# Starting the output projection inside the attention of a gated cross-attention block

**Trace summary.** How to read it: one execution, slowest core, us unless ns; L and a number is a source line. 1 busy time by engine, 2 the same in 40 slices (tenths; PEclk the granted TensorE clock), 3 DMA queues, 4 the chain that set the end, 5 groups by cost and what they waited for, 6 DMA issues and landing times. The chain is left out here.

```text
span 3077.1 us, 50977 instructions
## 1 busy us (share of the span) xinstructions
PE 2964.0 (96%) x14950; PEld 1784.3 (58%) x14950; DVE 2148.1 (70%) x3149; ACT 1631.7 (53%) x2968; POOL 1837.3 (60%) x887
## 2 busy tenths in 40 slices
PE   8999979999999999999999999999969799999999
PEld 6888754444444444444444444444436577777777
DVE  5555557777777777777777777777646787777775
ACT  3222226666666666666666666666621344444443
POOL 4655638888888888888888888888853000000000
PEclk9999979999999999999999999999989899999999
DMA  6666752222222212221222222122168200000000
GB/s 206 227 223 229 230 183 58 47 62 62 50 53 62 61 44 60 62 58 45 62 62 53 51 62 61 47 58 62 24 177 267 109 28 28 28 22 20 22 20 28
DMA packets 144977, 255.26 MB, mean 83 GB/s; under 512 B 22066, under 2 KB 63090, under 8 KB 137716
## 3 DMA queue, kind: packets, MB, share of 16 engines
q1 hardware_dynamic: 144884, 254.13, 29.2%
HBM read 162.32 MB, written 91.23 MB: 82 GB/s over the span
## 5 line engine op out<-in xcount | busy, mean ns | idle before, releaser
L844 DVE TENSOR_REDUCE at_half_max<-ps 128x1 f32<-128x1024 f32 x1024 | 1216.6, 1220 | 463.3 <-PE ps L672 457.6
L791 ACT ACTIVATE at_probT<-ps 128x512 f32<-128x512 f32 x2048 | 1058.0, 603 | 455.2 <-PE ps L691 455.1
L584 POOL TENSOR_TENSOR at_gp_sum<-at_gp_sum,at_probT 128x1024 f32<-128x1024 f32 x512 | 1218.0, 2379 | 42.3
L672 PE MATMUL ps<-k_stack,q_stack 96*128 96x512 f32 x2048 | 706.5, 427 | 14.4 <-issue 11.9
L691 PE MATMUL ps<-q_stack,k_stack 98*128 98x512 f32 x2048 | 656.6, 402 | 2.1 <-ACT at_probT L791 2.1
L672 PEld LDWEIGHTS ps<-k_stack,q_stack 96*128 96x128 f32 x2048 | 349.5, 191 | 490.9 <-issue 324.0
L725 PE MATMUL ps<-at_probT,v_head 128*32 128x512 f32 x4096 | 492.5, 598 | 0.9 <-ACT at_probT L791 0.9
L691 PEld LDWEIGHTS ps<-q_stack,k_stack 98*128 98x128 f32 x2048 | 385.0, 188 | 175.8 <-ACT at_probT L791 106.4
L579 POOL TENSOR_TENSOR at_gp_sum<-at_probT 128x1024 f32<-128x1024 f32 x128 | 306.2, 2392 | 267.0 <-ACT at_probT L791 267.0
L1396 POOL TENSOR_TENSOR x_keep<-x_keep,b_half 128x2048 f32<-128x2048 f32 x8 | 37.5, 4686 | 555.2 <-DVE x_keep L1419 555.2
L1449 DVE SCALAR_TENSOR_TENSOR ff_acc<-ps,s_t,ff_acc 128x512 f32<-128x512 f32 x384 | 288.1, 750 | 20.6 <-DVE ff_acc L1449 0.9
(11 more groups left out here) (171 smaller groups left out, 3444.0 us busy)
## 6 DMA issues: line engine op xcount, KB each, us to landing
k_stack<-kT_hi SPq DMA_DIRECT2D x128, 256.0 KB, 4.9
kT_hi<-pi_out_hi SPq DMA_DIRECT2D x16, 1024.0 KB, 4.4
kT_lo<-pi_out_lo SPq DMA_DIRECT2D x16, 1024.0 KB, 6.7
v_heads<-pi_v_out SPq DMA_DIRECT2D x16, 1024.0 KB, 10.4
q_stack<-qT_hi SPq DMA_DIRECT2D x128, 128.0 KB, 3.4
k_stack<-kT_lo SPq DMA_DIRECT2D x64, 256.0 KB, 4.2
v_head<-v_heads SPq DMA_DIRECT2D x64, 256.0 KB, 5.1
pi_c_in<-in_ctx_dram SPq DMA_DIRECT2D x16, 768.0 KB, 9.9
```

Source lines behind the costliest of these rows:

```text
L584: pool.tensor_tensor(gp_sum[lane % 2][:, :, :], gp_sum[lane % 2][:, :, :], pairs[:, 2 * i + 2:2 * i + 4, :], ALU.add).then_inc(gp_added, 1)
L672: mm = pe.matmul(ps[:, n, :], q_stack[buf][0:PARTS, rows], k_stack[buf][0:PARTS, BANK * n:BANK * (n + 1)], start=True, stop=True)
L791: act.activation(probT[lane % 2][:, kv, :], src, ACT.Exp).then_inc(exp_done, 1)
L844: dve.tensor_reduce(dst, src, AX_X, ALU.max).then_inc(max_done, 1)
```

**Starting point.**

- time, median of 3 runs: 3081.51 us (3080.73 to 3082.74)
- the profiled execution: 3078.93 us, span 3077.1 us
- busy: TensorE, VectorE, ScalarE, GpSimd: 96%, 70%, 53%, 60%
- granted TensorE clock over the span: 0.98

**Computes.**

```python
def attention(query, key_value, ...):
    attn = jnp.einsum('bhqd,bhkd->bhqk', q, k) * scale
    attn = jax.nn.softmax(jnp.clip(attn, -CLAMP, CLAMP), axis=-1)
    x = jnp.einsum('bhqk,bhkd->bqhd', attn, v).reshape(B, Nq, Cq)
    return x @ Wo + bo
x = x + jnp.tanh(g_xattn[0]) * attention(layernorm(x), ctx_768, ...)
x = x + jnp.tanh(g_ffn[0]) * feed_forward(x, ...)   # layernorm, fc1, silu, fc2, residual
```

**Patch.** Wo is loaded and split at the start of the attention. The bias is built there too, as two nonzero rows of a tile of 128 rows, and is multiplied by a full tile of ones. The inverse sums of the first three batches are made by VectorE in the last score steps. Chunk 0 is loaded, multiplied and split by VectorE during the last steps of the attention, and its 48 matmuls and 4 bias matmuls stand in steps 516 to 519, in the PSUM banks of the scores. Chunk 1 is loaded into the space of a probability tile that is no longer read, and split by VectorE, before the block ends. `project_out` begins with the matmuls of chunk 1 and the loads of chunks 2 and 3; its own sums are laid out over 128 partitions instead of 32.

```diff
-        early_sums = [t[0:EARLY * HALVES, :] for t in (clipped[:, 0:BANK], clipped[:, BANK:2 * BANK], ones_wide)]
+        INVERT, PROJECT = STEPS - 2 * QT, STEPS + 4
+        early = T["early"]
+        out_in = [(H["k_stack"][1], H["k_stack"][2]), (T["oT_in1"], T["inverse1"])]
+        bias_raw, bias_lo = (clipped[0:2, BANK * i:BANK * (i + 1)] for i in range(2))
+        def first_outputs(half, which):
+            if half == 0:
+                return out_in[0][which][:, :].bitcast(F32).rearrange("p (k n) -> p k n", n=BANK)
+            return out_in[1][which][:, :, :]
...
+            pool.wait_ge(wo_split, 1)
+            pool.tensor_tensor(T["w_lo"][:, :, :], T["wo_raw"][:, :, :], T["w_hi"][:, :, :].bitcast(F32),
+                               ALU.subtract).then_inc(wo_split, 1)
             run_steps(pool, step, UNITS, BODY, first=1)
...
+                    if isinstance(n, int) and n == N_HEADS - 1:
+                        load_early_sums()
                     need(sp, tile_done, HALVES * KVT * (n - BUFS + 1))
...
                 if (n := at(base, slot, 2, BUFS, N_HEADS)) is not None:
                     lay_out_maxima(n, (slot - 2) % BUFS, 1)
+                    if isinstance(n, int) and n == N_HEADS - 1:
+                        sp.dma_start(bias_raw, bo.partition_broadcast(2)).then_inc(bias_in, 16)
+                        sp.wait_ge(tile_done, HALVES * KVT * (N_HEADS - 1))
+                        load_inverse(0)
...
-                        if last and half == 0:
-                            load_early_sums()
                         if last and half == 1:
-                            sp.wait_ge(inverted, 3)
-                            sp.dma_start(inv_d[0:EARLY, :].rearrange("h (a n) -> (h a) n", n=BANK), early_sums[0]) \
-                                .then_inc(sums_in, 16)
+                            sp.wait_ge(fold_done, UNITS - 1)
+                            load_outputs(1)
+                            load_inverse(1)
                         sp.wait_ge(gather_done, HALVES * n + half + 1)
                         cols = slice(BANK * half, BANK * (half + 1))
...
                 if (n := at(base, slot, 1, BUFS, N_HEADS)) is not None:
                     lay_out_maxima(n, (slot - 1) % BUFS, 0)
+                    if isinstance(n, int) and n == N_HEADS - 1:
+                        sp.wait_ge(inverted, 5)
+                        sp.dma_start(by_partition(inv_d), early[:, 0, :]).then_inc(inv_stored, 16)
+                        sp.wait_ge(tile_done, HALVES * KVT * (N_HEADS - 2))
+                        load_outputs(0)
...
             def load_early_sums():
                 for half in range(HALVES):
                     sp.wait_ge(stored[half], 64 * EARLY)
-                sp.wait_ge(max_done, 2 * STEPS)
                 for i in range(3):
-                    sp.dma_start(early_sums[i], sum_d[i][0:EARLY, :].rearrange("h (a n) -> (h a) n", n=BANK)) \
-                        .then_inc(sums_in, 16)
+                    sp.dma_start(early[:, i, :], by_partition(sum_d[i])).then_inc(sums_in, 16)
+            def load_outputs(half):
+                sp.dma_start(first_outputs(half, 0), oT_d[0:HEADS * D, BANK * half:BANK * (half + 1)]
+                             .rearrange("(k p) n -> p k n", p=P)).then_inc(out_loaded[half], 16)
+            def load_inverse(half):
+                sp.wait_ge(inv_stored, 16)
+                heads = inv_d[0:HEADS, BANK * half:BANK * (half + 1)].rearrange("(k g) n -> g k n", g=P // D)
+                for g in range(P // D):
+                    sp.dma_start(first_outputs(half, 1)[D * g:D * (g + 1), :, :], heads[g].partition_broadcast(D)) \
+                        .then_inc(out_loaded[half], 16)
+            sp.dma_start(T["wo_raw"][:, :, :], wo.rearrange("(k p) n -> p k n", p=P)).then_inc(wo_loaded, 16)
...
+            def project_first(kt, tiles):
+                if kt == 0:
+                    pe.wait_ge(max_done, 2 * STEPS)
+                    pe.wait_ge(wo_split, 2)
+                pe.wait_ge(out_lo, kt + 1)
+                for t in tiles:
+                    for n, (a, b) in enumerate((("oT_hi", "w_hi"), ("oT_hi", "w_lo"), ("oT_lo", "w_hi"))):
+                        pe.matmul(ps[:, t, :], T[a][0][:, kt, P * t:P * (t + 1)], T[b][:, kt, :],
+                                  start=(kt == 0 and n == 0), stop=False)
+                if kt == QT - 1:
+                    pe.wait_ge(bias_done, 6)
+                    for t in tiles:
+                        mm = pe.matmul(ps[:, t, :], T["ones_r"][:, :], T["bias"][:, :], start=False, stop=True)
+                    mm.then_inc(T["first_done"], 1)
+            def project_at(base, slot, tiles):
+                if isinstance(base, int) and not clipping and 0 <= (kt := UNROLL * base + slot - PROJECT) < QT:
+                    project_first(kt, tiles)
...
                 scores(base, slot, 1)
                 keys(base, slot, 0)
                 keys(base, slot, 1)
                 spread_maxima(base, slot)
+                project_at(base, slot, (0, 1))
...
                 scores(base, slot, 3)
                 keys(base, slot, 2)
                 keys(base, slot, 3)
+                project_at(base, slot, (2, 3))
             run_steps(pe, step, STEPS, UNROLL, first=1, tail=TAIL)
+            if clipping:
+                for kt in range(QT):
+                    project_first(kt, (0, 1))
+                    project_first(kt, (2, 3))
...
+            act.wait_ge(wo_loaded, 16)
+            act.activation(T["w_hi"][:, :, :], T["wo_raw"][:, :, :], ACT.Identity).then_inc(wo_split, 1)
             by_path(act, act_steps)
...
+            def invert_early(n):
+                if n in (0, 1):
+                    dve.wait_ge(sums_in, 48)
+                    need(dve, inverted, n)
+                    dve.tensor_tensor(early[:, 0, :], early[:, 0, :], early[:, n + 1, :], ALU.add).then_inc(inverted, 1)
+                elif n < 5:
+                    dve.wait_ge(inverted, 2)
+                    part = early[:, 0, P * (n - 2):P * (n - 1)]
+                    dve.reciprocal(part, part).then_inc(inverted, 1)
...
                 split_maxima(base, slot)
+                if isinstance(s, int) and s >= INVERT:
+                    invert_early(s - INVERT)
...
+            spread = A["ident"][:, :].unsqueeze(1).to_broadcast([P, BANK // P, P])
+            dve.tensor_scalar(T["ones_r"][:, :], A["ident"][:, :], 0.0, 1.0, ALU.mult, ALU.add).then_inc(bias_done, 1)
+            dve.tensor_scalar(T["bias"][:, :].rearrange("p (a n) -> p a n", n=P), spread, 0.0, None, ALU.mult) \
+                .then_inc(bias_done, 1)
             by_path(dve, dve_steps)
-            dve.wait_ge(sums_in, 48)
-            for i in range(1, 3):
-                need(dve, inverted, i - 1)
-                dve.tensor_tensor(early_sums[0], early_sums[0], early_sums[i], ALU.add).then_inc(inverted, 1)
...
+            dve.wait_ge(bias_in, 16)
+            dve.wait_ge(bias_done, 2)
+            bias = T["bias"][0:2, :]
+            dve.tensor_copy(bias, bias_raw).then_inc(bias_done, 1)
+            dve.wait_ge(bias_done, 3)
+            dve.tensor_tensor(bias_lo, bias_raw, bias.bitcast(F32), ALU.subtract).then_inc(bias_done, 1)
+            dve.wait_ge(bias_done, 4)
+            dve.tensor_scalar(bias_lo, bias_lo, A["ident"][0:2, 1:2], None, ALU.mult).then_inc(bias_done, 1)
+            dve.wait_ge(bias_done, 5)
+            dve.scalar_tensor_tensor(bias, bias.bitcast(F32), A["ident"][0:2, 0:1], bias_lo, ALU.mult, ALU.add) \
+                .then_inc(bias_done, 1)
+            dve.wait_ge(wo_split, 2)
+            dve.wait_ge(bias_done, 6)
+            dve.wait_ge(max_done, 2 * STEPS)
+            for half in range(HALVES):
+                dve.wait_ge(out_loaded[half], 80)
+                for kt in range(QT):
+                    n = QT * half + kt
+                    tile = clipped[:, BANK * (kt % 2):BANK * (kt % 2 + 1)]
+                    need(dve, out_lo, n - 1)
+                    dve.tensor_tensor(tile, first_outputs(half, 0)[:, kt, :], first_outputs(half, 1)[:, kt, :], ALU.mult) \
+                        .then_inc(out_divided, 1)
+                    dve.wait_ge(out_divided, n + 1)
+                    dve.tensor_copy(T["oT_hi"][half][:, kt, :], tile).then_inc(out_hi, 1)
+                    dve.wait_ge(out_hi, n + 1)
+                    dve.tensor_tensor(T["oT_lo"][half][:, kt, :], tile, T["oT_hi"][half][:, kt, :].bitcast(F32),
+                                      ALU.subtract).then_inc(out_lo, 1)
...
-            for s in range(CH):
+            for s in range(AHEAD, CH):
                 par = s % 2
-                pool.wait_ge(o_loaded[par], 80 * (s // 2) + 80)
+                pool.wait_ge(o_loaded[par], 80 * (s // 2))
                 for kt in range(KT):
                     pool.tensor_tensor(oT_in[par][:, kt, :], oT_in[par][:, kt, :], inverse[par][:, kt, :], ALU.mult) \
...
                 if c >= 3:
```

(149 more changed lines are left out.)

**Forecast.** The prediction took the kernel to be bound in turn by latency, TensorE and DMA where the change acts. 39.4 - 13 - 3 = 23 us, plus 1 us for the padded bias, gave 3081.5 - 24 = 3057.5, predicted 3058 us, range 3046 to 3069.

**Effect.** New time over old: 0.9979, so close to no change.

| | before | after |
|---|---|---|
| time, median of 20 runs each | 3081.85 us (3080.47 to 3083.81) | 3075.66 us (3069.72 to 3082.07) |
| ratio after to before, 95% interval | | 0.9979 (0.9972 to 0.9986) |
| profiled execution, span | 3077.1 us | 3073.5 us |

What follows compares the result with a forecast made beforehand.

Steps and rivals of the forecast that it cites:

- 39.4 us off TensorE's path: Between attention and projection: the 23.0 us gap without matmuls and the 16.4 us first chunk leave TensorE's path.
- a later end of the attention: Attention's tail: 52 added matmuls (12 us of TensorE) and waits for VectorE's splits make it end 13 us later.
- waking and one wait: After the attention: 3 us lost to TensorE waking up and waiting for chunk 2.
- the padded bias: Projection: row tiles at 3.03 instead of 3.42 us, 11 us over 28 tiles, of which 1 us was counted.
- all three: Attention's tail: added matmuls, waits for VectorE's splits, and block end waiting for chunk 1's late loads and split; together 13 us.
- The loads, forecast at 80 us: Projection: some 24 MB must land before the last chunk, near 80 us at 299 GB/s.
- The reason given: Projection: DMA is saturated, share 1.06 at 299 GB/s, so most of the padded bias's 11 us is not collected.
- The way named for a slower kernel: Attention's tail: late splits stall TensorE to half clock, attention ends 45 us later, 3088 us; chance of slower 0.04.

**Why the prediction was right in its direction and wrong in its size.**

**The main cause.** The change was worth 6.2 us instead of 24 us because after it the projection, which works through chunks of 512 rows, waits for its loads. They begin only when the attention's block ends, and the change moved the first DMA of the projection from 2257.7 to 2278.7 us. It took some 5 MB (two chunks with their inverse sums, and Wo) out of the stage's loads, an estimated 16 us at the 313 GB/s of the kernel before, and started the rest 21.0 us later. So chunks 4 to 7 landed at 2322, 2336, 2350 and 2368 us, where the kernel before had them at 2321, 2335, 2349 and 2363 us. TensorE could only use up the lead that loads had over it: chunk 7 had lain 16.4 us before its first matmul, of which 7.4 us are needed to multiply, round and split. The 9.0 us between them, less the 4.3 us by which chunk 7 landed later, are the 4.7 us by which it began earlier, and the last projection matmul ended 5.1 us earlier, at 2388.3 instead of 2393.4 us. Runs show from both sides that loads set the pace only after the change: with the inverse sums of chunks 3 to 7 not loaded, the kernel before kept its time (3079.8 us) and the changed kernel came down to 3063.4 us, so that the change was worth 16.5 us instead of 6.2 us. No run started the loads earlier. That their later start is what costs is read from the traces, and what their rate adds to it was not isolated: from 2324 to 2360 us DMA moved 302 to 316 GB/s here, and 339 GB/s in the kernel before once its bias was padded. Why the rates differ is open.

**The sum, term by term.** The forecast was 39.4 us off TensorE's path, less 13 us for a later end of the attention, less 3 us for waking and one wait, plus 1 us for the padded bias. By TensorE's times in the two traces the first term held, the second was 20.8 us, and behind it, from the start of chunk 1 to the last projection matmul, 13.5 us were lost (109.9 us instead of 96.4 us) where the forecast had lost 2 us. 39.4 - 20.8 - 13.5 leaves the 5.1 us.

**The gap and the first chunk, 39.4 us off TensorE's path.** This was seen rightly. The 23.0 us without a matmul between the attention and the projection and the 16.4 us of the first chunk left that path, and TensorE's second chunk began at 2278.4 instead of 2297.0 us, 18.6 us earlier.

**The attention's end, forecast 13 us later.** It was 21 us. TensorE, in order, stood 6.1 us before the first split of chunk 0; the 52 matmuls took about 14 us, the first six 0.43 us each; and TensorE's last fold ended at 2271.9 us, but the block closed at 2278.1 us, when VectorE had split chunk 1, whose loads waited for the last fold but one and were issued at 2260.6 us. The prediction named all three and gave them too little. That wait of 6.1 us is in the main the chain of chunk 0's inverse sums (load, then three VectorE operations), not the building of the bias in front of it: with the bias built at the attention's start VectorE still stood 11.1 us before the inverse sums had landed, TensorE's wait was 5.1 us, and the kernel's ratio to the kernel before was 0.9982, against 0.9979 without that move, which is no clear difference.

**The loads, forecast at 80 us from the block's end to the landing of chunk 7.** The step that failed is that these 80 us were held against the padded bias alone, while the rest of the gain was added up by TensorE's times, with 3 us for waking and one wait. TensorE waited 7.9 us for chunk 2 and 8.4 us for chunks 4, 6 and 7, and came out of these waits at half clock (told below under the stalls). The loads took 88.9 us (2278.7 to 2367.6 us) for some 26 MB instead of 24; in the traces of two variants with the same loads, the bias built early and the padding undone, it was 83.4 and 85.7 us. One stretch of 12 us moved 209 GB/s although DMA's share was 1.04; the small loads of the feed-forward's vectors and of its scale rows were issued from 2292 to 2304 us, just before and in it, and in the kernel before from 2276 to 2286 us, when TensorE was still waiting for chunk 0 or at it; that these loads slowed the others was not tested. With the block's end 8 us later than counted (the forecast put it near 2270 us) the last landing came some 17 us later than the forecast's own figures give, about the difference between 24 and 6 us.

**The padded bias, forecast at 1 us of 11 because DMA was full.** In the changed kernel this was borne out: with the padding undone it took 3073.7 us, ratio 0.9985 against 0.9979, although each row tile cost 3.37 instead of 2.95 us. The reason given was wrong for the kernel it was read from, so there is luck in this hit: loads paced the changed kernel because they had lost their lead. A DMA share of 1.06 stood in the rows of the kernel before, but loads did not set the pace there: they ran ahead into free buffers, and with the padded bias alone that kernel took 3068.5 us, 11.3 us less, and DMA moved 339 GB/s at the same share, up from 313 GB/s. The Trainium skill, "Perfetto Trace Analysis", section "Identifying the Most-Contended Engine", says to judge DMA by the utilization of HBM and not by occupancy, since 16 engines make occupancy misleading. The traces agree: 313 and 339 GB/s at one share of 1.06. Whether loads or TensorE set the pace was to be read elsewhere in the same trace: how long a landed chunk lay before its first matmul, 16.4 us for chunk 7.

**Stalls that throw TensorE to half clock.** The way named for a slower kernel showed only in part: the granted clock was 0.90 in the attention's tail, and the time did not rise over that of before. But the waits behind the tail had the same effect. After the gap between the blocks and after each wait for chunks 2, 4, 6 and 7 matmuls followed one another in 0.43 us instead of 0.23 us (half clock; the mean granted clock was 0.75 from 2300 to 2312 us). There were 44 such intervals in the stage, an estimated 9 us. How much of it lay on the path is known for chunk 7 alone, with nothing behind it to wait for: 13.4 us instead of the 11.8 us of four tiles at 2.95 us.

**What to carry to other kernels.**

Moving work from a stage that loads pace, or will pace once its matmuls are cheaper, into the tail of the stage before helps only by as much as the loads come earlier; if the loads wait for that tail's end, lengthening the tail delays them all. Read the lead of the loads (from landing to first use) before counting a gain on TensorE: when the lead is gone, the next microsecond has to come from DMA. Try the cheap part of a change alone: here padding the bias gave 11.3 us by itself (ratio 0.9961), and the whole change, with the restructuring around it, was no better (0.9979).

**What the runs showed of the hardware that was not expected.**

A matmul over 2 rows among matmuls over 128 is dearer than one over 128: the row tile cost 3.42 us with the 2-row bias in the kernel before (bias matmuls at 2376.23 and 2379.65 us) and 3.02 us with the bias padded to 128 rows (bias matmuls at 2343.44 and 2346.46 us).

VectorE's operations on a mere 2 x 512 elements took 2.48 to 2.74 us while GpSimd was adding 128 x 1024 tiles in about 2.6 us each (four in 10.39 us from 2230.74 us), and its 128 x 512 multiplication 2.67 us; once GpSimd had nothing to do the same multiplication took 0.68 us. The Trainium skill, "SBUF — State Buffer", section "SBUF: two separate sides", calls the port pair of the two an exclusive lock held for a whole instruction, which an operation with two SBUF inputs or in a two-port mode must take. The trace agrees: three such short operations and the multiplication behind them took about as long as one GpSimd addition each.

The changed kernel also scatters more: 12.4 us between the slowest and the fastest of 20 runs, 12.6 us of 11 runs with its padding undone and 19.9 us of 11 runs with its bias built early, against 3.3 us of 20 runs and 6.8 us of 22 runs of the kernel before and 2.5 us of 5 runs with the padded bias alone. In the three traces of the changed kernel and these two variants the loads took 88.9, 85.7 and 83.4 us to the landing of chunk 7, and these executions took 3075.3, 3071.6 and 3070.8 us. That the landing times make the scatter is likely, but was not tested.
